# The own tile's value product moved from ahead of the first K product to behind the values of tile 3

## The diff under test

The own V product (`project_own(1)`) leaves its place around the first cycle's logits, ahead of `project_k(1)`, and stands between `project_v(3)` and `project_v(4)`. Its input, written by `own_mix(1)` at the same time as before, goes to a tensor of its own (`own_v_mix`), since the ring of three mixed tiles is needed in between. It writes pair C, which is why the V products of tiles 4 to 7 change pairs and wait for later `weighted_v` steps (two tiles back). ScalarE copies its result out (`store_own(1)`) behind the second group of scan weights, and no longer behind the first cycle's tanh. `mix(3)` waits for nothing of the own V product any more, `project_k(2)` waits for the own difference instead of the copied values, and `project_r` waits for them.

```diff
--- before.py
+++ after.py
@@ -118,6 +118,7 @@
         xt_own = sb("xt_own", M, 1 + TN)
         MIXED = 3
         mixed = sb("mixed", MIXED, M, TN)
+        own_v_mix = sb("own_v_mix", M, TN)
         v_high = sb("v_high", NT - SPLIT, M, TN, dt=F32R)
         v_low = sb("v_low", NT - SPLIT, M, TN, dt=F32R)
         w_v_high = sb("w_v_high", M, C, dt=F32R)
@@ -317,7 +318,7 @@
         def k_pair(n):
             return PAIR_A if n and n % 2 == 0 else PAIR_B
 
-        V_PAIR = {0: PAIR_A, 1: PAIR_C, 2: PAIR_A, 3: PAIR_B, 4: PAIR_C, 5: PAIR_A, 6: PAIR_B, 7: PAIR_A}
+        V_PAIR = {1: PAIR_C, 2: PAIR_A, 3: PAIR_B, 0: PAIR_C, 4: PAIR_A, 5: PAIR_B, 6: PAIR_A, 7: PAIR_B}
         R_PAIR = PAIR_C
         O_PAIR = PAIR_C
 
@@ -574,7 +575,6 @@
             store_shares(2)
             act.wait_ge(s_const, 1)
             tanh_logit(0)
-            store_own(1)
             S.preload_act_table_set(EXP_LN_SET)
             act.wait_ge(s_wv, 16)
             S.copy(w_v_high[:, :, :], w_kvr[:, 1, :, :]).then_inc(s_wvhigh, 1)
@@ -608,6 +608,7 @@
             act.wait_ge(s_merge, 4)
             S.activation(cand_exp[:, :, :], cand_rel[:, :, :], ACT.Exp).then_inc(s_mexp, 1)
             scan_weights(1, TOKEN_W, 1.0, decay)
+            store_own(1)
             exponentials(7)
             scan_weights(2, STATE_Y, -1.0, vecs[:, FIRST:FIRST + M])
             scan_weights(3, TOKEN_Y, 1.0, neg_first)
@@ -684,7 +685,7 @@
             def own_mix(w):
                 dve.wait_ge(s_own, 1)
                 for m in range(M):
-                    V.scalar_tensor_tensor(out=mixed[:, ring(0, w), m, :], in0=d_own[:, m, :],
+                    V.scalar_tensor_tensor(out=(mixed[:, ring(0, 0), m, :], own_v_mix[:, m, :])[w], in0=d_own[:, m, :],
                                            scalar=scalar((K_MIX, V_MIX)[w], m), in1=xt_own[:, m, 0:TN],
                                            op0=ALU.mult, op1=ALU.add).then_inc(s_mix0, 1)
 
@@ -693,8 +694,6 @@
                     dve.wait_ge(s_first, 5)
                 if n == 2:
                     dve.wait_ge(s_kown, M)
-                elif n == 3:
-                    dve.wait_ge(s_vown, M)
                 elif n > 3:
                     dve.wait_ge(s_kp, M * (n - 3))
                 for m in range(M):
@@ -1021,17 +1020,17 @@
                 pe.wait_ge(s_mix0, M * (w + 1))
                 if w:
 
-                    pe.wait_ge(s_own, 1)
+                    pe.wait_ge(s_wvd, M)
                 else:
 
                     pe.wait_ge(s_es, 1)
-                plain_project((k_pair(0), V_PAIR[0])[w], w, mixed[:, ring(0, w), :, :], (s_kown, s_vown)[w], chunks)
+                plain_project((k_pair(0), V_PAIR[0])[w], w, (mixed[:, ring(0, 0), :, :], own_v_mix)[w], (s_kown, s_vown)[w], chunks)
 
             def project_k(n, chunks=range(M)):
                 if n == 1:
                     pe.wait_ge(s_kv, M)
                 elif n == 2:
-                    pe.wait_ge(s_kv, 2 * M)
+                    pe.wait_ge(s_own, 1)
                 else:
                     pe.wait_ge(s_max, M * (n - 2))
                 for m in chunks:
@@ -1053,10 +1052,8 @@
                         pe.wait_ge(s_max, M * 6)
                     elif n == 3:
                         pe.wait_ge(s_max, M * 7)
-                    elif n < 7:
-                        pe.wait_ge(s_wvd, M * (n - 3))
                     else:
-                        pe.wait_ge(s_wvd, M * 5)
+                        pe.wait_ge(s_wvd, M * (n - 2))
                     if n < SPLIT:
                         pe.wait_ge(s_wv, 16)
                         pe.wait_ge(s_vmix, M * n)
@@ -1088,7 +1085,7 @@
             def project_r(steps):
                 pe.wait_ge(s_wro, 32)
                 pe.wait_ge(s_radd, 1)
-                pe.wait_ge(s_wvd, M * 4)
+                pe.wait_ge(s_kv, 2 * M)
                 product_steps(R_PAIR, 2, d_own, s_rown, steps)
 
             def layer1(c, chunks=range(M)):
@@ -1155,9 +1152,7 @@
             project_own(0)
             layer3(0)
             transpose_x(2)
-            project_own(1, (0,))
             logits(0)
-            project_own(1, (1,))
             project_k(1)
             transpose_x(3)
             project_k(2)
@@ -1179,6 +1174,7 @@
 
             project_v(2)
             project_v(3)
+            project_own(1)
             project_v(4)
             layer1(1)
             project_v(5, (0, 1, 2))
```

## The program it belongs to

```python
xn = _layernorm(x, axis=-1)
xx = jnp.pad(xn, ((0, 0), (1, 0), (0, 0)))[:, :-1, :]       # the previous token
xk = xn * time_mix_k + xx * (1.0 - time_mix_k)              # xv, xr in the same way
k, v, r = xk @ Wk.T, xv @ Wv.T, xr @ Wr.T
# wkv, token by token, w = -exp(time_decay), u = time_first:
no = jnp.maximum(o, u + kt)
y  = (exp(o-no) * p + exp(u+kt-no) * vt) / (exp(o-no) * q + exp(u+kt-no))
no2 = jnp.maximum(w + o, kt)
p, q, o = exp(w+o-no2) * p + exp(kt-no2) * vt, exp(w+o-no2) * q + exp(kt-no2), no2
s = (sigmoid(r) * y) @ Wo.T
# the coupled net, on out = xn, three cycles; gf is one small net on the mean of xn
tf = sigmoid(4-layer net with gelu(out))
out = out + (0.1 + adaptive_range * (0.7 * gf + 0.3 * tf - 0.5) * 2.0) * twist(out)
result = x + s * silu(out)
```

## The kernel as it stood

| what | value |
|---|---|
| time, median of 3 runs | 112.91 us (112.33 to 124.44) |
| profiled execution, its own time | 112.67 us |
| span of its slowest core | 110.9 us |
| spans of the 8 cores | 108.2 to 110.9 us |
| granted TensorE clock, by core | 0.986 to 0.998 of full speed |
| TensorE (PE) busy | 99.0 us, 89% |
| VectorE (DVE) busy | 94.2 us, 85% |
| ScalarE (ACT) busy | 73.5 us, 66% |
| GpSimd (POOL) busy | 36.1 us, 33% |

### One profiled run, no edit

How to read it: one execution, slowest core, us unless ns; L and a number is a source line. 1 busy time by engine, 2 the same in 40 slices (tenths; PEclk the granted TensorE clock), 3 DMA queues, 4 the chain that set the end, 5 groups by cost and what they waited for, 6 DMA issues and landing times.

```text
span 110.9 us, 1262 instructions; the slowest of 8 cores (108.2 to 110.9 us)
## 1 busy us (share of the span) xinstructions
PE 99.0 (89%) x326; PEld 50.9 (46%) x326; DVE 94.2 (85%) x236; ACT 73.5 (66%) x127; POOL 36.1 (33%) x67
## 2 busy tenths in 40 slices
PE   3986999979999997979999999999999999998800
PEld 3976554343454534346444454444344554643200
DVE  0159899999957999999697999999999489999990
ACT  4104959577756679499979479999922499635620
POOL 3022533989988094935688000000000000000000
PEclk9999999999999999999999999999999999999998
DMA  1979999950000000000000000000000005000013
GB/s 20 187 231 310 323 303 369 334 186 0 6 0 6 0 0 0 0 0 0 0 0 0 3 0 0 6 0 0 0 0 0 0 0 185 4 0 0 0 46 143
DMA packets 3190, 7.38 MB, mean 67 GB/s; under 512 B 480, under 2 KB 752, under 8 KB 3184
## 3 DMA queue, kind: packets, MB, share of 16 engines
q1 hardware_dynamic: 3008, 7.28, 20.8%
q10 hardware_dynamic: 176, 0.04, 0.2%
HBM read 6.79 MB, written 0.52 MB: 66 GB/s over the span
## 4 chain that ended last, share of the span: by engine, by line
DVE 31%; PE 30%; ACT 23%; issue 7%; DMA 6%; SPq 0%; DVEq 0%; ACTq 0%
PE ps L1041 12%; DMA x_all<-x 6%; DVE mixed L703 5%; DVE x_all L706 5%; DVE stats L661 4%; PE ps L1072 4%; PE ps L997 4%; PE ps L1015 3%; DVE weight L730 2%; DVE mixed L687 2%; ACT mixed L529 2%; ACT xn_stage L529 2%; ACT weight L514 2%; DVE xn_stage L675 2%; ACT xn_stage L532 2%
## 5 line engine op out<-in xcount | busy, mean ns | idle before, releaser
L1041 PE MATMUL ps<-mixed,w_kvr 128*128 128x512 f32 x56 | 25.0, 592 | 0.0
L1072 PE MATMUL ps<-x_all,w_kvr 128*128 128x512 f32 x40 | 18.4, 599 | 0.0
L661 DVE BATCH_NORM_STATS2 stats<-x_all 128x6 f32<-128x256 f32 x32 | 11.3, 411 | 6.5 <-DMA x_all<-x 6.5
L1041 PEld LDWEIGHTS ps<-mixed,w_kvr 128*128 128x128 f32 x56 | 10.2, 190 | 11.0 <-issue 10.0
L477 ACT ACTIVATE prev_v<-ps,one_minus 128x512 f32<-128x512 f32 x14 | 9.6, 688 | 6.4 <-PE ps L997 6.3
L412 POOL TENSOR_SCALAR xn_stage<-x_all,neg_mean,rstd 128x256 f32<-128x256 f32 x24 | 13.4, 571 | 1.0 <-issue 1.0
L703 DVE SCALAR_TENSOR_TENSOR mixed<-ps,vecs,weight 128x512 f32<-128x512 f32 x14 | 10.4, 741 | 2.1 <-ACT weight L479 2.1
L997 PE MATMUL ps<-ident,xn_stage 128*128 128x128 f32 x64 | 9.2, 277 | 3.0 <-DVE x_all L706 1.6
L1072 PEld LDWEIGHTS ps<-x_all,w_kvr 128*128 128x128 f32 x40 | 7.4, 190 | 8.2 <-issue 8.1
L997 PEld LDWEIGHTS ps<-ident,xn_stage 128*128 128x128 f32 x64 | 7.1, 141 | 8.2 <-issue 4.9
L722 DVE CUSTOM_DVE_ANT_0 weight<-ps,far 128x512 f32<-128x512 f32 x14 | 9.2, 682 | 1.8 <-PE ps L1041 1.8
(11 more groups left out here) (153 smaller groups left out, 173.0 us busy)
## 6 DMA issues: line engine op xcount, KB each, us to landing
x_all<-x SPq DMA_DIRECT2D x7, 512.0 KB, 11.1
x_all<-x SPq DMA_DIRECT2D x2, 256.0 KB, 5.3
x_all<-x_own_t SPq DMA_DIRECT2D x1, 512.0 KB, 3.4
out<-h SPq DMA_DIRECT2D x2, 256.0 KB, 2.1
w_c<-cn_w_p SPq DMA_DIRECT2D x1, 256.0 KB, 7.9
w_kvr<-wk_p SPq DMA_DIRECT2D x1, 256.0 KB, 8.3
w_kvr<-wv_p SPq DMA_DIRECT2D x1, 256.0 KB, 9.6
r_tanh<-distance_in SPq DMA_DIRECT2D x1, 256.0 KB, 10.6
```

What stands on the lines that cost most here:

```text
L661: V.bn_stats(stats[:, n, k, :], raw(n, k)).then_inc(s_stat, 1)
L1041: last = mm(ps[:, k_pair(n) + m, :], w_kvr[:, 0, k, columns], mixed[:, ring(n, 0), k, :], start=(k == 0), stop=(k == M - 1))
L1072: last = mm(bank, w_kvr[:, 1, k, columns], mixed_v(n)[:, k, :], start=(k == 0), stop=(k == M - 1))
```

## On the chip

Slower: a run takes 0.61% more time than it did.

| what | before | changed |
|---|---|---|
| time, median of 20 executions | 112.45 us | 113.18 us |
| ratio, with its 95% interval | | 1.0061 (1.0044 to 1.0078) |
| profiled execution, its own time | 112.67 us | 113.45 us |
| span of the slowest core | 110.9 us | 111.7 us |
| PE, DVE, ACT busy | 99.0, 94.2, 73.5 us | 97.9, 94.1, 73.6 us |

The changed kernel is slower by 0.6%, some 0.7 us. (The ratio uses none of the executions above 124 us, which both kernels have; one of them was among the first three of the kernel before, whose median was therefore 112.91 us.) The forecast had +1.0 us, on those 112.91 us; twenty executions put the kernel before at 112.45 us, so that 113.9 us stood 1.45 us above it.

The account below looks back on a forecast made before the run. The prediction had TensorE, then VectorE (34 to 48 us), then TensorE again set the pace. A 3.5 us product cost less 2.3 us gained is 1.2, or about 1.0 us with the shorter product: +1.0 us, 113.9 us, range 112.5 to 115.2.

Parts of the forecast that it names:

- The K phase gains only what VectorE stood idle: Up to the handoff at 47.81 us, VectorE can use only its idle 2.3 us, so everything there comes 2.3 us earlier.
- The product costs 3.5 us behind the K phase: Behind the handoff, between the values of tiles 3 and 4, TensorE gets the own V product's 3.5 us back as work.
- TensorE works without a pause from 48 to 100 us in the kernel before, with ScalarE just ahead of it: From 48 to about 100 us TensorE sets the pace without a pause; ScalarE loses about 0.7 us and stays just ahead.
- the forecast's 1.0 us: Delay at the second cycle's first and second layers: 3.5 - 2.3 = 1.2 us, about 1.0 with the product's shorter length.
- ScalarE's new stop is no cause: Ahead of the last exponentials ScalarE stops for the own values, loses about 0.7 us and stays just ahead.
- The new pair waits cost nothing: Later pair waits (two tiles back) are already met; VectorE's waits for tiles 4 and 5 fall into 1.82 us of slack.
- A later coupling factor delays VectorE to the end: At the second cycle's turn the coupling factor comes 1.0 us later, and VectorE is full from there to the end.
- The strongest counter-case, a K phase that gains the whole 3.5 us: VectorE has more slack than its timeline shows, late waits hide the product: about 1.3 us less, 111.6 us; no separate chance.

## Review

### Why the direction was right and the size wrong

The main cause of the measured outcome: the own V product takes 3.44 us of TensorE. Taking it out of its first place makes the K phase end only 2.46 us earlier, because VectorE becomes full there; in its new place TensorE has next to nothing to hide it in and pays all of it. The difference is 0.98 us, of which 0.25 us fill a wait of TensorE for ScalarE that was there anyway, so the second cycle's second layer comes 0.74 us later (81.55 us instead of 80.81), and everything behind it.

- **The K phase gains only what VectorE stood idle: right.** The forecast took 2.3 us from three waits of VectorE; 2.46 us came (TensorE's last wait for a mix ends at 45.35 instead of 47.81 us). VectorE's busy time between 24.60 and 45.40 us rose from 18.48 to 20.77 of 20.80 us. With two VectorE instructions (0.87 us, the products of distance and decay) left out, the changed kernel gained 0.7 us (ratio 0.9997 to the kernel before, against 1.0061) and the kernel before nothing (ratio 0.9997); there VectorE only waited longer.
- **The product costs 3.5 us behind the K phase: right**, 3.44 us in the trace, with no pause of TensorE on either side of it.
- **TensorE works without a pause from 48 to 100 us in the kernel before, with ScalarE just ahead of it: wrong, and this step mis-sized the sum.** The forecast charged the difference between what the product costs and what the K phase gains in full at the second layer, as 1.0 us. In the kernel before TensorE waited there for ScalarE's gelu: its six filler instructions began at 77.98 us and take 2.58 us, so it was free at 80.56 us and began the layer at 80.81. The chain that ended last ran on ScalarE there, from 64 us to this layer. The delay of 0.98 us first used up that quarter of a microsecond. When ScalarE was given less work in the kernel before, by leaving out most of the exponentials of half a tile, its gelu came 0.40 us earlier but the layer only 0.26 us, and 0.3 us were gained in all (ratio 0.9973, 0.9954 to 0.9993). 3.44 - 2.46 - 0.25 = 0.73 us; the trace shows 0.74 us, and the medians differ by 0.73 us.
- **That the forecast's 1.0 us is close to the 0.98 us is in part luck.** Its terms give 3.5 - 2.3 = 1.2 us, or 1.12 us with the product at 3.44 us and the waits at 2.32 us as printed; it went by 1.0 us without saying what else shortens it. And the K phase gained 0.14 us more than the printed waits, which the forecast had no term for.
- **The level was off too.** The forecast's 113.9 us started from 112.91 us, a median of three executions; twenty gave 112.45 us. So of the 0.7 us between 113.9 and the measured 113.18 us, about 0.46 us is the starting point and 0.3 us the size of the change.
- **ScalarE's new stop is no cause: right.** It stops 0.89 + 1.13 us for the own values, its gelu starts 0.74 us later (forecast: about 0.7), and it ends within 0.1 us of TensorE's fillers, which looks like a cause. With the copies moved behind the third group of scan weights the stop was gone, and the kernel took 112.98 us (ratio 1.0058 against 1.0061); the second layer moved by 0.03 us. In the changed kernel the two engines are tied at this step, and relieving ScalarE alone gives nothing.
- **The new pair waits cost nothing: right.** No value product in the changed kernel has printed idle time of TensorE ahead of it, and behind the second layer the same rows start 0.74 to 0.76 us late all the way (82.63 and 83.37 us, 91.32 and 92.08 us). VectorE's new waits for the values of tiles 4 and 5, 2.06 and 1.36 us, fall into slack: 1.60 us of idle time are still left ahead of the second cycle's turn, against 1.82 us before.
- **A later coupling factor delays VectorE to the end: right, with 0.76 us in place of 1.0.** The second cycle's turn starts at 89.73 instead of 88.97 us, and VectorE's last instruction at 108.35 instead of 107.60 us.
- **The strongest counter-case, a K phase that gains the whole 3.5 us, did not come about**, since VectorE had no more slack than its timeline showed. What that reading left unsaid is that the K phase then holds idle TensorE time. With the product cut into four matmuls and put into that phase the kernel took 110.43 us, ratio 0.9832 (0.9802 to 0.9863), and the phase was no longer than without it (20.79 against 20.78 us from the first K product to the fifth). My own expectation for this run had been 111.3 us, because it summed the idle times as printed, 3 x 0.70 us.

### What to carry to other kernels

Here the gain from moving work out of a stretch was capped by the idle time of the next engine in it (2.46 us of 3.44), and in a stretch in which its own engine was full the work cost its full length. So look for a new place in which that engine stands idle. The Trainium skill ("Perfetto Trace Analysis", Optimization Strategy) says that a kernel in which the most-contended engine changes over time may get faster by interleaving such stretches. Here the runs agree: with the 3.44 us behind the K phase the kernel was 0.7 us slower than before, and with them strewn among the K products it was 2 us faster. Before pricing a delay, look at the step where it arrives for a wait that it can hide in, and ask it of starts: a row without a printed idle time can still stand a quarter of a microsecond late.

### What the runs showed of the hardware

Reported lengths of TensorE rows are longer than the time they hold the engine. Four turned blocks of 128x128 in float32 show 0.60 to 0.63 us and let the next work start after 0.43 us; eight float32 matmul instructions over 512 columns show 3.60 us and take 3.44 us. VectorE rows overlap in the same way by less: tile maxima of 0.69 us follow each other after 0.62 us (30.33 and 30.95 us). The idle time of TensorE printed before the next row is short by that difference, 0.70 where 0.90 us passed, and small gaps (0.23 us at 33.12 us, 0.25 us at the second layer of the kernel before) aren't printed at all. Differences between starts are free of this.
